# A four-stage graph network on one core: cross-partition maxima moved from GpSimd to TensorE and VectorE, the first graph's adjacency loads placed after its stacks, new planner constants

## The chip, the cores and the metric

The kernel runs on one core of one Trainium2 chip. The metric is the device time of one execution in microseconds. The time before is 1900.62 us, the median of 3 runs from 1898.87 to 1901.77. Engines are named as the profile names them: PE is TensorE's matmul side and PEld its weight load, DVE is VectorE, ACT is ScalarE, POOL is GpSimd, SP is SyncE, which issues all the DMAs here.

## What is computed

For each of 8 graphs of 1024 nodes with 128 features, four residual layers follow one another, each on `relu(layernorm(x))`, all with the same 1024x1024 adjacency:

```python
h = relu(layernorm(x)); x = x + L0(h, adj)   # 4-head attention masked by adj, projection, layernorm
h = relu(layernorm(x)); x = x + L1(h, adj)   # 3 steps of a gated graph network: A^T (h W), then a GRU cell
h = relu(layernorm(x)); x = x + L2(h, adj)   # per node the maximum over its first 25 neighbours, then a linear layer
h = relu(layernorm(x)); x = x + L3(h)        # 2 relational convolutions, edges where adj == 1
```

Two small numbers are needed on the way. L2 takes at most 25 neighbours of a node, so the kernel asks whether any node has more (`maxdeg`). It also asks, for each of the 8 tiles of 128 columns, how many neighbour slots its fullest node uses: six slots of every tile are done unconditionally, and a sorted table of what each tile needs beyond six drives a loop with run-time bounds. Both numbers are maxima over the 128 partitions.

## The kernel before, in words

A graph is 8 tiles of 128 nodes. Attention has 32 steps (tile by head): scores (L981), the mask with its row minimum on DVE (`masked`, L1295), the exponential on ACT (L782), eight PE transpositions (L991), two ACT copies (L793). After each fourth step `weigh` (L1005) sums a tile, and `close` takes that tile through a chain of small operations on DVE, ACT, PE and POOL: `y_add`, `y_stats`, `y_mean`, `x_scale`, then POOL's `rstd_y` (L689 and L692, the power -0.5), then DVE's `x_mid` (L1333), `x_stats`, `x_mean`, POOL's `rstd_a`, `shift_a` and ACT's `affine_a` (L735). Only after tile 7 can the state be turned and the first gather of the recurrence (L925) be finished. The recurrence has 3 layers of gathers and gates. L2 (`choose`) turns the adjacency with transposing DMAs after `limit` (L1400), counts (L1091), ranks, and then works through 48 slots per graph: one-hot on DVE (L1444), two matmuls per half on PE (`pick`, L1103 and L1104), one maximum per half on DVE (L1450). L3 (`convolve`) uses a second copy of the adjacency, `edge1`, which POOL makes from int32 tiles (L719); each tile has one buffer, so its next load (`raw1`, L617) waits for POOL.

POOL also does the two maxima over partitions, once each per graph: `max_all` (L704 to L707) and `count_all` (L709 to L712), each a `partition_all_reduce`. `max_all` feeds `limit`, which casts the value (L1404) and loads it into a register; `count_all` feeds `find_table` (L1430 to L1436).

**Order.** Every engine runs a fixed list, and an engine that waits lets nothing pass. The lists are made when the kernel is built. `Plan` (L62) holds every stage with its engine, a cost in us, what it needs, its PSUM turns and a due time. `Plan.ordered` (L75) simulates the engines and always starts the ready stage that can start soonest, the due time deciding among equals. The due times come from the constants at the top (`PERIOD`, `CHOOSE`, `TURN_EDGE` ... and `OFFSETS`), so work of neighbouring graphs is interleaved: while graph g is in its attention, the picks and convolutions of graph g-1 run beside it. The two reductions stand in the plan with a cost of 8 on POOL. PSUM banks are two rings, `a` with 4 banks and `b` with 3; picks, ranks, counts and convolutions take turns in `b`, and a bank is filled again only when its last user has drained it.

**The first graph.** SP issues the constants, the first two adjacency tiles into the two `raw` buffers, and then interleaves the 16 stack DMAs of 128 KB (`stack_head`, L619 to L624: four for each head, which put the parts of q and k in place) with more adjacency tiles of 512 KB (`raw_load`, L608 to L612). DVE turns each adjacency tile into a mask with `barred` (L1280 to L1287). The plan's needs say only this about these loads:

```python
if t >= 2:
    add("sp", 2.4, ("raw", g, t), ("barred", g, t - 2), lag=2.0, due=due)
add("dve", 0.6, ("barred", g, t), ("raw", g, t), ...)
```

`gate_hn` (L1059) is the first gate of a recurrent layer and needs, in layer 0, only the turned state.

Of the kernel before, what the change touches and what calls it, by code (L numbers as in the profile page):

```python
# [40 lines left out]
MOST_KEY = (SLOTS - FIXED) * 2 * TILES + 2 * TILES - 1  # L41
PERIOD, BEGIN, STEP, RECUR, LAYER = 233.6, 217.47, -1.56, 120.93, 41.94
CHOOSE, SLOT, CONVOLVE, SLACK = 167.03, 2.96, 100.99, 0.01
EDGE, EDGE1, RANK, TURN_EDGE = 117.08, -1024.64, -9.06, 344.7
LATE, RAW, TABLE = 3, 4, -685.4
OFFSETS = {"affine_d": 112.1, "average": 50.7, "b_T": -5.2, "barred": -32.8, "elu": -108.9, "exp": 111.3,
           "fold": -12, "gate_in": -164.1, "gather": 25.8, "h_add": 64.5, "keep": 38.7, "max": -19.5,
           "onehot": 89.3, "part_high": 8.8, "pick": -15.2, "project": -84.1, "rank": -1.4, "rank_T": -74.2,
           "raw": 34.2, "recip": 51.4, "scale": -6.3, "scores": -76, "shift_a": 33.1, "split": 27.5,
           "state_low": 76.5, "stats_b": 32.9, "tanh_r": 4, "turn_b": 70.3, "turn_d": 195.4, "turn_prob":  # L50
           -2.8, "turn_recip": 7.1, "v_keep": 30.8, "values": 16.4, "weigh": 71.6, "x_add": -15.9, "x_mid":
           -9.7, "x_scale": -124.7, "y_add": 9.7, "y_stats": -17.2}
RINGS = {"a": 4, "b": 3}
# [74 lines left out]
def plan_of():  # L128
# [61 lines left out]
    def attend(g):  # L190

        for s in range(STEPS):
            t, hd = s // HEADS, s % HEADS
            due = g * PERIOD + STEP * s
            if hd == 0:
                if t >= 2:
                    add("sp", 2.4, ("raw", g, t), ("barred", g, t - 2), lag=2.0, due=due)
                add("dve", 0.6, ("barred", g, t), ("raw", g, t),
                    *(each("turn_edge", g - 1) if t >= 2 else [("edge", g - 1, t)]), due=due)
            start = [*both("v_keep", g), *both("x_add", g - 1), *(("stack", g, i) for i in heads)]  # L200
            add("pe", 0.43, ("scores", g, s), *(start if s == 0 else [("masked", g, s - 1)]), due=due)
            add("dve", 1.14, ("masked", g, s), ("scores", g, s), ("barred", g, t), ("turn_prob", g, s - WINDOWS, 1), due=due)
            add("act", 1.13, ("exp", g, s), ("masked", g, s), due=due)
            for j in halves:
                add("pe", 0.455, ("turn_prob", g, s, j), ("exp", g, s), ("prob_T", g, s - 1, j), due=due)
                add("act", 0.48, ("prob_T", g, s, j), ("turn_prob", g, s, j), ("weigh", g, (s - RING) // HEADS, 1),
                    ("split", 0, LAYERS - 1), ("split_h", 0), due=due)
            if hd == HEADS - 1:
                for k in range(2):
                    add("pe", 1.07, ("weigh", g, t, k), *both("prob_T", g, s), ("y_add", g, t - 1), due=due)  # L210
                add("act", 1.13, ("edge", g, t), ("masked", g, s), *each("turn_edge", g - 1), due=due + EDGE)

    def close(g):

        for t in tiles:
            due = g * PERIOD + STEP * HEADS * (t + 1)
            add("dve", 0.09, ("recip", g, t), ("exp", g, HEADS * t + HEADS - 1), ("turn_recip", g, t - 2), due=due)
            add("pe", 0.36, ("turn_recip", g, t), ("recip", g, t), ("weigh", g, t, 1), due=due)
            add("act", 0.16, ("keep", g, t), ("turn_recip", g, t), ("output", g, t - 2), due=due)
# [13 lines left out]
        add("dve", 0.1, ("maxdeg", g), *each("edge", g), due=due + EDGE)  # L233
        add("pool", 8, ("max_all", g), ("maxdeg", g), due=due + EDGE)
        for j in halves:
# [9 lines left out]
    def recur(g):  # L245

        for l in range(LAYERS):
# [5 lines left out]
            for j in halves:  # L253
                at = (g, l, j)
                add("act", 0.5, ("u_high", *at), ("gather", g, l, 1), due=due)
                add("dve", 0.6, ("u_low", *at), ("u_high", *at), due=due)
                add("pe", 0.65, ("gate_hn", *at), ("state_low", *at), due=due,
                    turns=[(f"{g}.hn{l}_{j}", "a", ("hold_n", *at))])
# [25 lines left out]
    def choose(g):  # L284
# [15 lines left out]
        add("dve", 0.15, ("count_max", g), ("counts", g), due=due)  # L300
        add("pool", 8, ("count_all", g), ("count_max", g), due=due)
        add("dve", 0.47, ("table", g), ("count_all", g), due=due + TABLE)
        for i in range(TILES * FIXED):
# [79 lines left out]
def program(nc, A, out):  # L383
# [8 lines left out]
    with ctx:  # L392
# [91 lines left out]
        slots_f = sb("slots_f", [P, TILES], f32)  # L484
        slots_all = sb("slots_all", [P, TILES], f32)
# [4 lines left out]
        maxdeg_all = sb("maxdeg_all", [P, 1], f32)  # L490
        maxdeg_i = sb("maxdeg_i", [1, 1], i32)
# [33 lines left out]
        out_ready, y_added, beta_added = sem("out_ready"), sem("y_added"), sem("beta_added")  # L525
        maxdeg_found, maxdeg_ready, limited = sem("maxdeg_found"), sem("maxdeg_ready"), sem("limited")
        limit_step = [sem(f"limit_step{g}") for g in range(BATCH)]
# [4 lines left out]
        h_ready, high_ready, low_ready = sem("h_ready"), sem("high_ready"), sem("low_ready")  # L532
        slots_known, table_ready, onehot_ready = sem("slots_known"), sem("table_ready"), sem("onehot_ready")
        extra_ready = [sem(f"extra_ready{g}") for g in range(BATCH)]
# [13 lines left out]
        with nc.Block() as block:  # L548
# [105 lines left out]
            def _(pool):  # L654
# [48 lines left out]

                def max_all(g):  # L704
                    pool.wait_ge(maxdeg_found, g + 1)
                    nc.gpsimd.partition_all_reduce(maxdeg_all[:, :], maxdeg[:, :], P,
                                                   bass.bass_isa.ReduceOp.max).then_inc(maxdeg_ready, 1)  # L707

                def count_all(g):  # L709
                    wait_drained(pool, f"{g}.counts")  # L710
                    nc.gpsimd.partition_all_reduce(slots_all[:, :], slots_f[:, :], P,
                                                   bass.bass_isa.ReduceOp.max).then_inc(slots_known, 1)  # L712

                def edge1_tile(g, t):
                    if g and t == 0:
# [7 lines left out]
                        "rstd_d": rstd_of("d"), "rstd_y": rstd_tile("y"),  # L723
                        "rstd_a": rstd_tile("a"), "beta": beta, "max_all": max_all, "count_all": count_all,
                        "edge1": edge1_tile}
                for name, g, *at in ORDER:
# [175 lines left out]
            def _(pe):  # L902
# [182 lines left out]
                def counts(g):  # L1085
# [8 lines left out]
                    last.then_inc(full(turn), 1)  # L1094

                def rank(g, t, j):
                    turn = f"{g}.rank{t}_{j}"
# [84 lines left out]
                def turn_conv(g, c, j):  # L1182
# [6 lines left out]
                        "gate_z": gate_z, "turn_state": turn_state, "turn_b": turn_b,  # L1189
                        "counts": counts, "rank": rank, "pick": pick, "extra": extra, "pool": pool_half,  # L1190
                        "degree": degree, "turn_deg": turn_deg, "turn_d": turn_d, "relate": relate, "conv": conv,
# [7 lines left out]
            def _(dve):  # L1199
# [149 lines left out]
                def find_maxdeg(g):  # L1349
                    dve.wait_ge(edge_ready, TILES * (g + 1))  # L1350
                    nc.vector.tensor_reduce(maxdeg[:, :], outdeg[:, :], axis=AX.X, op=ALU.max).then_inc(maxdeg_found, 1)

                def alow_half(g, l, j):
                    dve.wait_ge(ahigh_ready, count(g, LAYERS, l) * HALVES + j + 1)
# [69 lines left out]
                def count_max(g):  # L1424
# [107 lines left out]
                def h_add(g, j):  # L1532
# [11 lines left out]
                        "limit": limit, "stats_b": stats_b, "shift_b": shift_of("b"), "blow": blow,  # L1544
                        "count_max": count_max, "table": find_table, "onehot": onehot_pair,
                        "max": max_half, "extra": extra, "pool_add": pool_add, "stats_d": stats_d,
# [41 lines left out]
```

## Time and profile before

| | us |
|---|---|
| median of 3 runs | 1900.62 (1898.87 to 1901.77) |
| the profiled execution, its own time | 1894.08 |
| span of its trace, first to last instruction | 1892.3 |
| PE busy | 1679.6 (89%) |
| DVE busy | 1542.5 (82%) |
| ACT busy | 1168.0 (62%) |
| POOL busy | 431.1 (23%) |
| mean granted TensorE clock | 0.963 |

Busy time is time in which at least one instruction of the engine was in flight. An engine that waits inside its list is not busy, and nothing behind the waiting instruction runs. "issue" as a releaser means that no recorded instruction of another engine ended the wait. 1.78 us of the execution lie outside the span.

### The profile page before, as it was taken

Reading aid. Unit: us, or ns where it says so; the run is one execution under the profiler, and the core shown is the slowest. Engines: PE = TensorE matmul, PEld = TensorE weight load, DVE = VectorE, ACT = ScalarE, POOL = GpSimd, SP = SyncE. Lnnn points to the kernel's source line nnn. Section 1 sums busy time; section 2 is a strip of 40 time slices with the busy share of each in tenths; the row PEclk is TensorE's granted clock in tenths of the full one; section 3 lists DMA queues with packets and bytes.
Section 4 is the critical chain, followed back from the end, with each engine's and each line's share of the span. In section 5 each row is a group of like instructions: output and inputs, shape, how many; then the busy total and the mean of one; then the engine's idle time right before and its main releaser. Section 6 shows DMA issues by size and latency. Waiting matters only on the chain. (4 is left out here: it accounts for less than half of the span.)

```text
span 1892.3 us, 37524 instructions
## 1 busy us (share of the span) xinstructions
PE 1679.6 (89%) x13369; PEld 952.6 (50%) x13369; DVE 1542.5 (82%) x3291; ACT 1168.0 (62%) x2193; POOL 431.1 (23%) x432
## 2 busy tenths in 40 slices
PE   3887699899999899899998999899998999898766
PEld 1553266355654466455663556545663556544213
DVE  4755699779988699788988799897997799885883
ACT  2975498267954489457973589556882588544202
POOL 3510001002610134101521035102430035101310
PEclk7998899899999899999998999999999999999998
DMA  8301420034200431105310341106310342002200
GB/s 224 100 13 31 82 68 13 23 62 120 89 29 7 101 123 46 34 17 133 104 40 12 75 134 62 35 2 141 106 35 23 66 114 68 2 2 46 66 23 12
DMA packets 123139, 117.41 MB, mean 62 GB/s; under 512 B 72384, under 2 KB 98240, under 8 KB 122944
## 3 DMA queue, kind: packets, MB, share of 16 engines
q1 hardware_dynamic: 122944, 114.85, 23.1%
q8 instruction: 117, 1.92, 0.4%
q14 instruction: 78, 0.64, 0.1%
HBM read 77.08 MB, written 4.19 MB: 43 GB/s over the span
## 5 line engine op out<-in xcount | busy, mean ns | idle before, releaser
L1450 DVE TENSOR_TENSOR uT<-uT,G 128x512 f32<-128x512 f32 x752 | 503.2, 677 | 34.5 <-PE G L1104 33.0
L1103 PE MATMUL G<-onehot,high 128*128 128x512 f16 x776 | 302.9, 390 | 80.6 <-DVE uT L1450 65.5
L782 ACT ACTIVATE masked<-masked,negmax 128x1024 f32<-128x1024 f32 x256 | 297.7, 1163 | 58.1 <-DVE negmax L1295 57.7
L991 PE MATMUL AB<-ident,masked 128*128 128x128 f32 x2048 | 313.3, 277 | 17.5 <-ACT probT L793 12.4
L793 ACT ACTIVATE probT<-AB 128x512 f32<-128x512 f32 x512 | 300.7, 606 | 36.8 <-PE AB L991 23.8
L991 PEld LDWEIGHTS AB<-ident,masked 128*128 128x128 f32 x2048 | 246.3, 142 | 116.9 <-issue 28.5
L1104 PE MATMUL G<-onehot,low 128*128 128x512 f16 x776 | 302.5, 390 | 0.0
L719 POOL TENSOR_SCALAR edge<-raw 128x1024 uint8<-128x1024 int32 x64 | 236.2, 3691 | 242.8 <-DMA raw<-in_adj_dram 136.3
L1295 DVE CUSTOM_DVE_ANT_0 masked<-AB,edge 128x1024 f32<-128x1024 f32 x192 | 233.4, 1216 | 10.1 <-PE AB L991 7.8
L981 PE MATMUL AB<-stack 128*128 128x512 f16 x512 | 155.4, 385 | 35.6 <-DVE negmax L1295 28.7
L1103 PEld LDWEIGHTS G<-onehot,high 128*128 128x128 f16 (+1 forms) x776 | 76.5, 99 | 200.8 <-issue 136.2
L1444 DVE TENSOR_SCALAR onehot<-edgeT,slotnum 128x2048 f16<-128x2048 f16 x192 | 147.5, 775 | 7.2 <-PE G L1104 4.7
L925 PE MATMUL AB<-edge,ahigh 128*128 128x512 f16 x384 | 148.5, 387 | 1.4 <-DVE alow L1267 0.8
L925 PE MATMUL AB<-edge,alow 128*128 128x512 f16 x384 | 147.6, 384 | 0.0
L1005 PE MATMUL O<-probT,v 128*32 128x128 f32 x4096 | 138.4, 276 | 0.0
L839 ACT ACTIVATE probT<-AB,half_b 128x512 f32<-128x512 f32 x120 | 80.6, 682 | 73.3 <-PE AB L1053 73.1
L1005 PEld LDWEIGHTS O<-probT,v 128*32 128x32 f32 x4096 | 104.0, 109 | 41.4 <-issue 39.1
L1053 PE MATMUL AB<-ahT,whh 128*128 128x512 f16 x432 | 118.1, 383 | 3.0 <-DVE ahT L1363 2.1
L1053 PE MATMUL AB<-attU,wgate 128*128 128x512 f16 x432 | 115.1, 381 | 3.6 <-issue 3.0
L925 PE MATMUL G<-edge,chigh 128*128 128x512 fp8e4 x256 | 99.3, 388 | 2.5 <-DVE clow L1267 2.1
L925 PE MATMUL G<-edge,clow 128*128 128x512 fp8e4 x256 | 99.0, 387 | 0.0
L1295 DVE CUSTOM_DVE_ANT_0 masked<-AB,barred_first 128x1024 f32<-128x1024 f32 x64 | 78.2, 1221 | 25.0 <-PE AB L981 22.3
(175 smaller groups left out, 2595.6 us busy)
## 6 DMA issues: line engine op xcount, KB each, us to landing
raw<-in_adj_dram SPq DMA_DIRECT2D x128, 512.0 KB, 3.7
stack<-probT SPq DMA_DIRECT2D x128, 128.0 KB, 2.6
ah<-in_x_dram SPq DMA_DIRECT2D x8, 512.0 KB, 4.1
ax<-in_x_dram SPq DMA_DIRECT2D x8, 512.0 KB, 4.5
out_dram<-hc SPq DMA_DIRECT2D x8, 512.0 KB, 6.3
edgeT<-edge SPq DMA_TRANSPOSE x64, 3.4
rows<-in_rows_dram SPq DMA_DIRECT2D x1, 320.0 KB, 3.7
probT<-in_wihT_dram SPq DMA_DIRECT2D x1, 192.0 KB, 3.5
```

The lines of the kernel that those rows point to most:

```text
L719: nc.gpsimd.tensor_scalar(edge1[:, t, :], raw1[:, :], 1.0, float(F8_ONE), op0=ALU.is_equal, op1=ALU.mult).then_inc(edge1_ready, 1)
L782: nc.scalar.activation(masked[:, s % WINDOWS, :], masked[:, s % WINDOWS, :], ACT.Exp, scale=-1.0, bias=negmax[:, s:s + 1], accum_out=rowsu ...
L793: nc.scalar.activation(probT[:, s % RING, half_tiles(j), :], in_tiles(PT[:, j, :]), ACT.Copy).then_inc(probT_ready[j], 1)
L925: last = nc.tensor.matmul(bank, part[:, t, :], mask[:, t, half(j)], start=(t == 0 and i == 0), stop=(t == TILES - 1 and i == 1))
L981: last = nc.tensor.matmul(S[:, half(j)], qs[:, hd, t * P:(t + 1) * P], ks[:, hd, half(j)], start=True, stop=True)
L991: last = nc.tensor.transpose(PT[:, j, t * P:(t + 1) * P], masked[:, s % WINDOWS, m * P:(m + 1) * P], ident[:, :])
L1005: last = nc.tensor.matmul(O[HEAD * hd:HEAD * (hd + 1), 0:P], v[:, m, HEAD * hd:HEAD * (hd + 1)], probT[:, (t * HEADS + hd) % RING, m, :], ...
L1053: last = nc.tensor.matmul(bank, w, src, start=(k == 0), stop=(k == len(passes) - 1))
L1103: nc.tensor.matmul(bank, high[:, t, :], hot[:, half(j)], start=True, stop=False)
L1104: return nc.tensor.matmul(bank, low[:, t, :], hot[:, half(j)], start=False, stop=True)
L1295: nc.vector.tensor_tensor_reduce(out=masked[:, s % WINDOWS, :], in0=S[:, :], in1=barred_of(s // HEADS), scale=-1.0, scalar=3.0e38, op0=ALU ...
L1450: nc.vector.tensor_tensor(uT[:, half(j)], uT[:, half(j)], wait_filled(dve, turn), op=ALU.max).then_inc(empty(turn), 1)
```

## The change

Both reductions leave POOL. A column of 128 maxima is turned into a row of PSUM by a PE transposition, and DVE takes the maximum along the row. For `maxdeg` that is one transposition (`turn_maxdeg`) and one DVE reduction, which writes the integer directly, so the cast of `limit` goes away. For the slot counts it is a transposition to 8 rows (`turn_counts`), a DVE reduction to a column of 8, and a second small transposition (`row_counts`) whose row `find_table` reads from PSUM. The three transpositions take three new turns of ring `b` per graph. In graph 0 the plan lets adjacency tiles 2 to 7 be loaded only after the last head's stack has been issued. `gate_hn` of layer 0 gets one more need, the last `weigh`. Two PE costs in the plan are raised, and all the planner's constants are new, so the lists of all engines are made anew.

```diff
-PERIOD, BEGIN, STEP, RECUR, LAYER = 233.6, 217.47, -1.56, 120.93, 41.94
-CHOOSE, SLOT, CONVOLVE, SLACK = 167.03, 2.96, 100.99, 0.01
-EDGE, EDGE1, RANK, TURN_EDGE = 117.08, -1024.64, -9.06, 344.7
-LATE, RAW, TABLE = 3, 4, -685.4
+PERIOD, BEGIN, STEP, RECUR, LAYER = 267.28, 253.75, -1.37, 71.46, 42.82
+CHOOSE, SLOT, CONVOLVE, SLACK = 193.02, 3.07, -633.5, 0.01
+EDGE, EDGE1, RANK, TURN_EDGE = 281.74, -1048.47, -36.37, 573.58
+LATE, RAW, TABLE = 3, 4, -259.94
...
@@ attend
-                    add("sp", 2.4, ("raw", g, t), ("barred", g, t - 2), lag=2.0, due=due)
+                    add("sp", 2.4, ("raw", g, t), ("barred", g, t - 2), *([] if g else [("stack", g, HEADS - 1)]), lag=2.0, due=due)
...
-                    add("pe", 1.07, ("weigh", g, t, k), *both("prob_T", g, s), ("y_add", g, t - 1), due=due)
+                    add("pe", 1.13, ("weigh", g, t, k), *both("prob_T", g, s), ("y_add", g, t - 1), due=due)
@@ close
-            add("pe", 0.36, ("turn_recip", g, t), ("recip", g, t), ("weigh", g, t, 1), due=due)
+            add("pe", 0.45, ("turn_recip", g, t), ("recip", g, t), ("weigh", g, t, 1), due=due)
...
-        add("pool", 8, ("max_all", g), ("maxdeg", g), due=due + EDGE)
+        add("pe", 0.15, ("turn_maxdeg", g), ("maxdeg", g), due=due + EDGE, turns=[(f"{g}.maxdeg", "b", ("max_all", g))])
+        add("dve", 0.2, ("max_all", g), ("turn_maxdeg", g), due=due + EDGE)
@@ recur
-                add("pe", 0.65, ("gate_hn", *at), ("state_low", *at), due=due,
+                add("pe", 0.65, ("gate_hn", *at), ("state_low", *at), *([("weigh", g, TILES - 1, 1)] if l == 0 else []), due=due,
@@ choose
-        add("pool", 8, ("count_all", g), ("count_max", g), due=due)
-        add("dve", 0.47, ("table", g), ("count_all", g), due=due + TABLE)
+        add("pe", 0.15, ("turn_counts", g), ("count_max", g), due=due, turns=[(f"{g}.counts_T", "b", ("count_all", g))])
+        add("dve", 0.2, ("count_all", g), ("turn_counts", g), due=due)
+        add("pe", 0.1, ("row_counts", g), ("count_all", g), due=due, turns=[(f"{g}.counts_row", "b", ("table", g))])
+        add("dve", 0.47, ("table", g), ("row_counts", g), due=due + TABLE)
@@ POOL
-                def max_all(g):
-                    pool.wait_ge(maxdeg_found, g + 1)
-                    nc.gpsimd.partition_all_reduce(maxdeg_all[:, :], maxdeg[:, :], P,
-                                                   bass.bass_isa.ReduceOp.max).then_inc(maxdeg_ready, 1)
-
-                def count_all(g):
-                    wait_drained(pool, f"{g}.counts")
-                    nc.gpsimd.partition_all_reduce(slots_all[:, :], slots_f[:, :], P,
-                                                   bass.bass_isa.ReduceOp.max).then_inc(slots_known, 1)
@@ PE
+                def turn_maxdeg(g):
+                    turn = f"{g}.maxdeg"
+                    pe.wait_ge(maxdeg_found, g + 1)
+                    nc.tensor.transpose(fill(turn)[0:1, 0:P], maxdeg[:, 0:1], ident[:, :]).then_inc(full(turn), 1)
+
+                def turn_counts(g):
+                    turn = f"{g}.counts_T"
+                    wait_drained(pe, f"{g}.counts")
+                    nc.tensor.transpose(fill(turn)[0:TILES, 0:P], slots_f[:, :], ident[:, :]).then_inc(full(turn), 1)
+
+                def row_counts(g):
+                    turn = f"{g}.counts_row"
+                    wait_drained(pe, f"{g}.counts_T")
+                    nc.tensor.transpose(fill(turn)[0:1, 0:TILES], slots_col[:, 0:1],
+                                        ident[0:TILES, 0:TILES]).then_inc(full(turn), 1)
@@ DVE
+                def max_all(g):
+                    turn = f"{g}.maxdeg"
+                    nc.vector.tensor_reduce(maxdeg_i[:, :], wait_filled(dve, turn)[0:1, 0:P], axis=AX.X,
+                                            op=ALU.max).then_inc(empty(turn), 1)
@@ limit
-                    dve.wait_ge(maxdeg_ready, g + 1)
-                    link(nc.vector.tensor_copy(maxdeg_i[:, :], maxdeg_all[0:1, :]))
+                    wait_drained(dve, f"{g}.maxdeg")
@@ DVE
+                def count_all(g):
+                    turn = f"{g}.counts_T"
+                    nc.vector.tensor_reduce(slots_col[:, :], wait_filled(dve, turn)[0:TILES, 0:P], axis=AX.X,
+                                            op=ALU.max).then_inc(empty(turn), 1)
+
                 def find_table(g):
-                    dve.wait_ge(slots_known, g + 1)
-                    link(nc.vector.tensor_scalar(slots_all[0:1, :], slots_all[0:1, :], -float(FIXED), 0.0, op0=ALU.add,
-                                                 op1=ALU.max))
-                    link(nc.vector.scalar_tensor_tensor(keys[:, :], slots_all[0:1, :], 2.0 * TILES, slotnum[0:1, 0:TILES],
+                    turn = f"{g}.counts_row"
+                    nc.vector.tensor_scalar(slots_row[:, :], wait_filled(dve, turn)[0:1, 0:TILES], -float(FIXED), 0.0,
+                                            op0=ALU.add, op1=ALU.max).then_inc(empty(turn), 1)
+                    wait_drained(dve, turn)
+                    link(nc.vector.scalar_tensor_tensor(keys[:, :], slots_row[:, :], 2.0 * TILES, slotnum[0:1, 0:TILES],
```

The constants in `OFFSETS` are all new as well and are left out here.

## Rows read from the trace of the kernel before

**Rows 1.** The page: busy time of each engine, and its share of the span.

```profile
PE 1679.6 (89%) x13369; PEld 952.6 (50%) x13369; DVE 1542.5 (82%) x3291; ACT 1168.0 (62%) x2193; POOL 431.1 (23%) x432
```

**Rows 2.** Windows between two reductions: length, then PE, PEld, DVE, ACT, POOL busy, PEclk, DMA.

```profile
333.30:547.80 214.50, 202.85 (x1644) 116.76 (x1636) 187.58 (x407) 144.66 (x273) 53.78 (x49) 0.98 0.26 67
...
1206.60:1419.60 213.00, 202.17 (x1668) 118.12 (x1666) 187.71 (x408) 145.36 (x275) 53.36 (x50) 0.98 0.27 68
```

**Rows 3.** Timeline of POOL, graph 5: start, us, instruction, [idle before it <- what ended it].

```profile
1113.47 0.39 POOL L711 PARTITION_ALL_REDUCE slots_all<-slots_f  x1 [7.73 <-issue]
1121.37 3.68 POOL L719 TENSOR_SCALAR edge<-raw 128x1024 uint8<-128x1024 int32 x1 [7.50 <-issue]
...
1206.55 0.38 POOL L706 PARTITION_ALL_REDUCE maxdeg_all<-maxdeg  x1 [6.09 <-issue]
1214.84 0.25 POOL L689 TENSOR_SCALAR rstd_y<-meanvar_y 128x1 f32<-128x1 f32 x1 [7.92 <-issue]
```

**Rows 4.** Timeline of DVE and PE beside that second reduction.

```profile
1204.21 0.17 DVE L1245 BATCH_NORM_AGGREGATE meanvar_y<-stats_y 128x2 f32<-128x6 f32 x1
...
1215.86 0.35 DVE L1333 SCALAR_TENSOR_TENSOR ax<-ah,rstd_y,ax 128x128 f32<-128x128 f32 x1 [6.12 <-issue]
...
1216.96 0.38 PE L1103 MATMUL G<-onehot,high 128*128 128x512 f16 x1 [2.74 <-DVE uT L1450]
```

**Rows 5.** Timelines: the longest and the shortest such stop of DVE, and graph 0.

```profile
129.88 0.18 DVE L1245 BATCH_NORM_AGGREGATE meanvar_y<-stats_y 128x2 f32<-128x6 f32 x1
...
140.62 0.35 DVE L1333 SCALAR_TENSOR_TENSOR ax<-ah,rstd_y,ax 128x128 f32<-128x128 f32 x1 [6.10 <-POOL rstd_y L692]
...
342.20 0.35 DVE L1333 SCALAR_TENSOR_TENSOR ax<-ah,rstd_y,ax 128x128 f32<-128x128 f32 x1 [6.87 <-issue]
...
1644.06 0.35 DVE L1333 SCALAR_TENSOR_TENSOR ax<-ah,rstd_y,ax 128x128 f32<-128x128 f32 x1 [4.65 <-POOL rstd_y L692]
```

**Rows 6.** Windows of 30 us that begin at a `max_all`: graph 0 and graph 5.

```profile
130.00:160.00 30.00, 18.75 (x139) 9.13 (x137) 9.35 (x36) 8.72 (x16) 5.55 (x11) 0.77 0.06 18
...
1205.00:1235.00 30.00, 25.20 (x172) 12.05 (x171) 21.03 (x45) 8.21 (x15) 4.08 (x9) 0.89 0.14 40
```

**Rows 7.** Timeline of graph 0: SP's issues, PE's first scores, DVE's masks, ACT.

```profile
24.20 2.67 SPq L623 DMA_DIRECT2D stack<-probT  x4
...
28.73 1.03 PE L981 MATMUL AB<-stack 128*128 128x512 f16 x2 [5.18 <-DMA stack<-probT]
...
34.03 2.74 SPq L623 DMA_DIRECT2D stack<-probT  x4
...
41.43 0.69 DVE L1286 TENSOR_SCALAR edge<-raw 128x1024 bf16<-128x1024 int32 x1 [3.89 <-DMA raw<-in_adj_dram]
42.04 1.22 DVE L1295 CUSTOM_DVE_ANT_0 masked<-AB,barred_first 128x1024 f32<-128x1024 f32 x1
...
51.69 1.23 DVE L1295 CUSTOM_DVE_ANT_0 masked<-AB,barred_first 128x1024 f32<-128x1024 f32 x1 [0.39 <-PE AB L981]
```

**Rows 8.** Windows of graph 0 (columns as in rows 2).

```profile
20.00:40.00 20.00, 4.00 (x12) 1.37 (x10) 8.47 (x15) 2.56 (x5) 4.45 (x1) 0.65 0.79 191
...
42.00:125.00 83.00, 67.14 (x839) 46.14 (x840) 58.33 (x133) 77.15 (x147) 31.86 (x29) 0.97 0.26 83
```

**Rows 9.** Groups by line and shape: count | busy us, mean ns of one | idle before, releasers.

```profile
L1333 DVE SCALAR_TENSOR_TENSOR ax<-ah,rstd_y,ax 128x128 f32<-128x128 f32 x64 | 23.1, 361 | 60.0 <-issue 42.9 <-POOL rstd_y L692 16.5 <-DVE ah L1325 0.6
...
L1426 DVE TENSOR_REDUCE slots_f<-G 128x8 f32<-128x64 f32 x8 | 1.8, 219 | 2.0 <-PE G L1091 2.0
...
L1404 DVE CAST maxdeg_i<-maxdeg_all 1x1 int32<-1x1 f32 x8 | 1.1, 138 | 8.7 <-PE AB L925 4.5 <-issue 4.1
L1351 DVE TENSOR_REDUCE maxdeg<-outdeg 128x1 f32<-128x8 f32 x8 | 1.1, 134 | 1.0 <-ACT edge L800 1.0
```

**Rows 10.** The same view for PE's transpositions.

```profile
L991 PE MATMUL AB<-ident,masked 128*128 128x128 f32 x2048 | 313.3, 277 | 17.5 <-ACT probT L793 12.4 <-ACT masked L782 4.8
```

**Rows 11.** Who waited for whom: us in total, times, longest us.

```profile
PE G L1103 <- DVE uT L1450: 65.5, 59, 4.2
```

More of the change, by code:

```diff
@@ L41 @@
 MOST_KEY = (SLOTS - FIXED) * 2 * TILES + 2 * TILES - 1
-PERIOD, BEGIN, STEP, RECUR, LAYER = 233.6, 217.47, -1.56, 120.93, 41.94
-CHOOSE, SLOT, CONVOLVE, SLACK = 167.03, 2.96, 100.99, 0.01
-EDGE, EDGE1, RANK, TURN_EDGE = 117.08, -1024.64, -9.06, 344.7
-LATE, RAW, TABLE = 3, 4, -685.4
[L46 to L52, printed above, removed]
+PERIOD, BEGIN, STEP, RECUR, LAYER = 267.28, 253.75, -1.37, 71.46, 42.82
+CHOOSE, SLOT, CONVOLVE, SLACK = 193.02, 3.07, -633.5, 0.01
+EDGE, EDGE1, RANK, TURN_EDGE = 281.74, -1048.47, -36.37, 573.58
+LATE, RAW, TABLE = 3, 4, -259.94
+OFFSETS = {"affine_b": 5.4, "d_T": 10.6, "dhigh": 3.8, "exp": 63, "fold": -23.2, "gate_hn": 7.1, "gate_in":
+           -302.2, "gather": 67.4, "max": -52.9, "onehot": 75.9, "output": 28.1, "pick": -6.2, "pool": 37.7,
+           "prob_T": -110.3, "project": -94, "rank": 29.5, "raw": 8.6, "recip": 31.6, "scale": -66.5,
+           "scores": -274.7, "shift_a": 41.4, "state_low": 15, "turn_b": 114.6, "turn_prob": 14.9,
+           "turn_recip": -167.9, "values": 11.7, "weigh": 74.3, "weights": -64.6, "x_mean": -91.1, "x_scale":
+           -65.8, "y_add": -43.9, "y_mean": 32.1}
 RINGS = {"a": 4, "b": 3}
@@ L484, in program @@
         slots_f = sb("slots_f", [P, TILES], f32)
-        slots_all = sb("slots_all", [P, TILES], f32)
+        slots_col = sb("slots_col", [TILES, 1], f32)
+        slots_row = sb("slots_row", [1, TILES], f32)
         keys = sb("keys", [1, TILES], f32)
@@ L489, in program @@
         maxdeg = sb("maxdeg", [P, 1], f32)
-        maxdeg_all = sb("maxdeg_all", [P, 1], f32)
         maxdeg_i = sb("maxdeg_i", [1, 1], i32)
@@ L525, in program @@
         out_ready, y_added, beta_added = sem("out_ready"), sem("y_added"), sem("beta_added")
-        maxdeg_found, maxdeg_ready, limited = sem("maxdeg_found"), sem("maxdeg_ready"), sem("limited")
+        maxdeg_found, limited = sem("maxdeg_found"), sem("limited")
         limit_step = [sem(f"limit_step{g}") for g in range(BATCH)]
@@ L532, in program @@
         h_ready, high_ready, low_ready = sem("h_ready"), sem("high_ready"), sem("low_ready")
-        slots_known, table_ready, onehot_ready = sem("slots_known"), sem("table_ready"), sem("onehot_ready")
+        table_ready, onehot_ready = sem("table_ready"), sem("onehot_ready")
         extra_ready = [sem(f"extra_ready{g}") for g in range(BATCH)]
@@ L723, in _ @@
                         "rstd_d": rstd_of("d"), "rstd_y": rstd_tile("y"),
-                        "rstd_a": rstd_tile("a"), "beta": beta, "max_all": max_all, "count_all": count_all,
-                        "edge1": edge1_tile}
+                        "rstd_a": rstd_tile("a"), "beta": beta, "edge1": edge1_tile}
                 for name, g, *at in ORDER:
@@ L1189, in _ @@
                         "gate_z": gate_z, "turn_state": turn_state, "turn_b": turn_b,
-                        "counts": counts, "rank": rank, "pick": pick, "extra": extra, "pool": pool_half,
+                        "turn_maxdeg": turn_maxdeg, "turn_counts": turn_counts, "row_counts": row_counts, "counts": counts, "rank": rank, "pick": pick, "extra": extra, "pool": pool_half,
                         "degree": degree, "turn_deg": turn_deg, "turn_d": turn_d, "relate": relate, "conv": conv,
@@ L1544, in _ @@
                         "limit": limit, "stats_b": stats_b, "shift_b": shift_of("b"), "blow": blow,
-                        "count_max": count_max, "table": find_table, "onehot": onehot_pair,
+                        "max_all": max_all, "count_max": count_max, "count_all": count_all, "table": find_table, "onehot": onehot_pair,
                         "max": max_half, "extra": extra, "pool_add": pool_add, "stats_d": stats_d,
```

## The prediction

> **What bounds the kernel now.** I began with the busy shares. PE leads with 89% and DVE follows with 82% [rows 1], and the windows between two reductions show the steady state that these averages hide: an interval of 214.50 us has PE busy for 202.85 and DVE for 187.58 [rows 2]. So PE bounds a steady graph, and only some 11.7 us of an interval (214.50 - 202.85) are idle on it. Whatever the change frees on POOL can pay only where PE or DVE stands still for it. The timeline of POOL comes next. The reduction itself is short, 0.38 us, but there is nothing on POOL for 6.09 us ahead of it and for 7.92 us behind it: from 1200.46, the end of the instruction before, to 1214.84 the queue passes nothing else [rows 3]. Behind it waits rstd_y of a late tile, whose mean was there at about 1204.4 (1204.21 + 0.17), and DVE's x_mid waits for that at the head of its own list until 1215.86; DVE stands still for 6.12 us, and then PE, whose picks need DVE to drain their banks, for 2.74 [rows 4]. The same stop is there in all eight graphs, from 4.65 to 6.87 us long [rows 5]; the eight add up to 47.1 us, which is nearly all of the 60.0 us that x_mid waits in the whole run [rows 9].
>
> The second place is the start. In graph 0 DVE's list has four masks of adjacency tiles ahead of the first masked step. The first scores are issued at 28.73 and done at about 29.8 (28.73 + 1.03), but the fourth of these masks waits for its load until 41.43, and the first step runs at 42.04 [rows 7]. All engines stand: PE is busy for 4.00 us of the 20 from 20 to 40 us, and its clock is 0.65 on the mean [rows 8]. From 42 to 125 us ACT is busy for 77.15 of 83 us [rows 8], so attention there runs as fast as ACT lets it, and what the start loses is never made up.
>
> **The change, part by part.**
>
> *Adjacency tiles after the stacks (graph 0 only).* Four loads (tiles 2 to 5, one instruction of 512 KB each) leave their places between the 16 stack issues, and tiles 6 and 7 were behind them already. Their masks depend on them, so the plan can no longer put these ahead of the first step. The first step could run at 29.8 in place of 42.04, 12.2 us earlier. It does not all arrive: head 3's stack is issued from 34.03 to 36.77 [rows 7]. Without the three loads between (about 0.6 us each, 1.8 in all) that ends near 35.0. Head 0's stack was usable 1.9 us after its last issue (28.73 - 26.87) [rows 7]; I allow twice that, since tile loads follow, and the fourth step runs near 39. The fifth ran at 51.69 [rows 7] and can follow at about 41.2, one masked operation and its scores later. That is 10.5 us. Tile 2 is issued behind the stacks at about 35 and is needed at the ninth step, at some 50 us, so its load is covered; if DMA is slower than that, tile 2 is what comes late next. On SP the moved issues now stand behind the stacks and ahead of the raw1 loads of edge1; POOL waits there for loads anyway, and graph 0's edge1 is needed only after its recurrence. I take -10.5. Bounds: -12.2, and 0 if something else of the new list is put ahead of the first step.
>
> *max_all off POOL.* Eight times POOL's queue is open: rstd_y follows its mean at once. What goes is the stop on DVE. In graph 0 nothing else is there to do: in the 30 us from 130 PE is busy for 18.75 and DVE for 9.35 [rows 6], and x_mid at 140.62 [rows 5] would have run at about 131.4 (its mean was there at 130.06 [rows 5], and rstd_y takes 1.0 us from its start at 1214.84 to x_mid's at 1215.86 [rows 3, 4]; I give it 1.3), so -9. In graphs 1 to 7 the bound is either DVE's stop (41 us over seven, 5.9 each) or what PE stands idle in the window: 30 - 25.20 = 4.8 us [rows 6], with a clock of 0.89, which on busy time is some 1 us more. I take 5.5 each, -38.5. Together -47.5. Bounds: -79 (the whole delay of x_mid, 10 us in each of the seven, from 1205.7 to 1215.86 in graph 5, if all else waited for this chain), and -9, if in the steady graphs the next wait of the same chain takes all of it. That wait is the chain itself, x_stats, rstd_a, shift_a, affine_a, the turn and the first gather: it stays, and is late next.
>
> The Trainium skill (GPSIMD Engine Reference, Instruction dispatch) states that the first call of a freshly loaded kernel pays about 6 us to bring in its code. [...] By the page's figure alone the hold would be estimated at 6.4 us, x_mid would hardly have waited, and this term would be near 0; the trace decides.
>
> *count_all off POOL.* POOL is shut from 1105.74 to 1121.37 for the count [rows 3], and edge1's tiles with their serial loads start later by that much; the rstd_y of the next graph's first tiles queue behind them. Of x_mid's 60.0 us of waiting 12.9 are not those of the eight stops [rows 9]; I take half of this, -6. Bounds: -13 and 0. edge1 itself is needed only when the degrees are counted, well into the attention, so it is covered.
>
> *The new work.* Per graph three PE transpositions: 313.3 us for 2048 of them is 0.15 us each [rows 10], 3 x 8 x 0.15 = 3.7 us on PE. DVE gets two reductions of 128 elements in a row. The nearest rows are 134 ns for 8 elements and 219 ns for 64 [rows 9]; along that line it would be about 0.32 us for 128, so 0.64 per graph less the cast of 0.14 [rows 9]: 4 us in all, but DVE has 27 us of slack in an interval. I take PE's, rounded up to +4. Bounds: +2 and, with the added waits below, +13 (24 turns at 0.55 us, half of the 1.1 us that a pick waits on the mean when it waits for DVE [rows 11]). The added waits: turn_maxdeg waits on PE for DVE's maxdeg, turn_counts and row_counts for DVE's reductions, and each holds up whatever PE has next; DVE's three drains wait for PE in turn. Each needs only a short operation that the plan has put ahead, with work between.
>
> *gate_hn after the last weigh.* It costs nothing: in graphs 0 and 5 both weighs of the last tile already run ahead of it. The raised costs only shape the order.
>
> *The new order.* The lists can't be read off constants, and no row shows them. From below: the steady intervals keep 11.7 - 4.8 = 6.9 us of PE idle time [rows 2, 6] that a better order could still take, six times, -41. From above: it may open one stop per graph as long as the one that goes, +47. I take 0, in the middle, since no row of before is nearer to either end.
>
> Sum: -10.5 - 47.5 - 6 + 4 = -60. The profiled execution took 1894.08, so 1834.1; it lies 6.5 us below the median of the runs, which I add: **1840** (1840.6).
>
> **The rivals.**
>
> *A. More comes back.* With POOL's holds gone the plan's 8 us no longer misjudge 14 (6.09 + 0.38 + 7.92 = 14.4), the engines meet where the plan says, and half of the remaining idle time of PE goes: 0.5 x 41 = 20 us more, 1820; all of it gives 1799. For it: PE is the bound and its work does not change. Against it: part of that idle time is the serial entry of the recurrence and the ends of the convolutions.
>
> *B. The stop is given back.* PE bounds the steady graphs, and in graphs 1 to 7 the picks that DVE does earlier only bring its next wait forward. Then the steady term is near a quarter, -10, and the sum -10.5 - 9 - 10 + 4 = -25.5: 1875. For it: PE is 95% busy there [rows 2]. Against it: PE is seen idle right behind the stop.
>
> *C. Slower: PE stands in line for the new turns.* There are three banks in ring b. Each new turn is drained by a short DVE operation in DVE's fixed list, and until then one bank in three is missing to the picks, while PE, waiting at a turn for DVE, passes neither picks nor attention. The picks' longest wait for DVE is 4.2 us [rows 11]; at that price 24 turns cost 101 us, and the sum is -64 + 101 = +37, 1938. It decides from 64 / 24 = 2.7 us a turn. Against it: the 59 waits of today are 1.1 us on the mean.
>
> *D. The loads don't move the start.* The two first adjacency tiles and edge1's still share the DMA engines with the stacks, or another DVE stage takes the masks' place: the first term is lost, 1851. This is within my own range.
>
> **How the numbers follow.** The forecast (1826 to 1856, D in it) has 0.50, A 0.24, B 0.15, C 0.07; 0.04 is left for a change that nets nothing, where the new order loses what the holds give. A measurement of this kernel can tell about 0.2% (4 us) from no change. Faster by more than that: 0.50 + 0.24 + 0.15 and a part of the rest, 0.90; within it 0.03; slower 0.07. The range takes in most of A and nearly all of B: 1802 to 1876.
>
> **What would show it.** Right: POOL has no gap around maxdeg, x_mid waits less than 15 us in all, and the first masked step comes near 30 us with the fifth near 41; the steady interval is near 207 us with PE still near 202 busy. DVE's new reductions take 0.2 to 0.35 us, and waits of PE for the new turns are short. Wrong: the first masked step still near 40 us; a new long stop per graph, on whatever line, near the entry of the recurrence; or PE busy time that changes by more than 10 us, which this account does not have.

## The result, and the profile after

The kernel after takes 1814.34 us (median of 4 runs, 1809.94 to 1819.46) against 1899.8 before, now the median of 4 runs; the ratio is 0.955 with a 95% interval of 0.9518 to 0.9582. That is 85.5 us less. The forecast was 1840, the range 1802 to 1876. Its profiled execution took 1819.46 us, that of before 1894.08, so the two traces lie 74.6 us apart and not 85.5; the rest is spread between executions. The page of after, busy time of each engine:

```profile
PE 1662.0 (91%) x13393; PEld 947.1 (52%) x13393; DVE 1538.8 (85%) x3299; ACT 1168.2 (64%) x2193; POOL 435.9 (24%) x416
```

PE has 24 instructions more than in [rows 1] and is yet busy for 17.6 us less; DVE is busy for 3.7 us less. So of the 74.6 us between the traces 57.0 are PE's idle time (212.7 us before, 155.7 after) and 17.6 its busy time. The mean clock rose from 0.963 to 0.978, and a matmul of the picks takes 380 ns on the mean where it took 390, which over 1552 of them is most of the 17.6 us. A window of after, from POOL's addition of beta (`ax<-ax,rows`) in one graph to that in the next (columns as in [rows 2]):

```profile
1049.77:1255.48 205.71, 200.03 (x1673) 117.28 (x1673) 187.70 (x410) 145.34 (x274) 55.08 (x48) 1.00 0.27 70
```

It is 206 us long where [rows 2] have 213 and 214.5, with 6 us idle on PE where they have 11, and at the full clock. Single intervals differ by 12 to 14 us within either run, so here are all six from graph 1's addition of beta to graph 7's, first before, then after:

```profile
225.53:1519.83 1294.30, 1215.24 (x9891) 705.04 (x9890) 1127.40 (x2441) 868.98 (x1637) 293.07 (x286) 0.98 0.24 63
```

```profile
218.16:1463.06 1244.90, 1201.24 (x9925) 700.58 (x9924) 1127.31 (x2452) 870.57 (x1641) 299.11 (x274) 0.99 0.25 66
```

The mean interval is 207.5 us in place of 215.7: 5.9 us less idle on PE (13.2 to 7.3) and 2.3 us less busy. The end of the attention in graph 5 of after, POOL and DVE:

```profile
1164.29 0.38 POOL L691 TENSOR_SCALAR rstd_y<-meanvar_y 128x1 f32<-128x1 f32 x1 [3.46 <-DVE meanvar_y L1252]
...
1165.41 0.35 DVE L1340 SCALAR_TENSOR_TENSOR ax<-ah,rstd_y,ax 128x128 f32<-128x128 f32 x1 [0.82 <-POOL rstd_y L694]
```

and the window of 30 us there, to be held against the second of [rows 6]:

```profile
1155.00:1185.00 30.00, 29.56 (x202) 14.33 (x203) 26.60 (x55) 13.62 (x24) 4.50 (x8) 1.00 0.10 33
```

Now POOL waits for DVE, not DVE for POOL. The reciprocal root follows its mean within a microsecond, x_mid is held up for 0.82 us where [rows 4] have 6.12, and PE is busy for 29.56 of 30 us instead of 25.20. The groups of after by line and shape:

```profile
L1340 DVE SCALAR_TENSOR_TENSOR ax<-ah,rstd_y,ax 128x128 f32<-128x128 f32 x64 | 24.2, 378 | 8.0 <-POOL rstd_y L694 5.8 <-DVE ah L1332 0.8
...
L1443 DVE TENSOR_REDUCE slots_col<-G 8x1 f32<-8x128 f32 x8 | 2.2, 273 | 0.0
L1090 PE MATMUL G<-ident,maxdeg 128*1 128x128 f32 x8 | 2.2, 272 | 0.0
L1362 DVE TENSOR_REDUCE maxdeg_i<-G 1x1 int32<-1x128 f32 x8 | 2.2, 272 | 0.0
L1100 PE MATMUL G<-ident,slots_col 8*1 8x8 f32 x8 | 1.3, 165 | 0.0
L1448 DVE TENSOR_SCALAR slots_row<-G 1x8 f32<-1x8 f32 x8 | 1.2, 148 | 0.5 <-PE G L1100 0.5
```

x_mid's waiting fell from 60.0 us [rows 9] to 8.0. The new reductions take 0.27 us each, and the idle time ahead of the new work is 0.5 us in the whole run: PE and DVE find the other's half done when they reach it. PE's picks wait for DVE's maxima for 32.6 us, at most 1.7 at a time, where [rows 11] have 65.5 and 4.2.

The start of graph 0 after, DVE's first five masked steps:

```profile
28.90 1.23 DVE L1302 CUSTOM_DVE_ANT_0 masked<-AB,barred_first 128x1024 f32<-128x1024 f32 x1 [4.15 <-PE AB L972]
...
31.65 1.23 DVE L1302 CUSTOM_DVE_ANT_0 masked<-AB,barred_first 128x1024 f32<-128x1024 f32 x1 [1.51 <-PE AB L972]
...
37.84 1.23 DVE L1302 CUSTOM_DVE_ANT_0 masked<-AB,barred_first 128x1024 f32<-128x1024 f32 x1 [4.96 <-PE AB L972]
...
43.85 1.22 DVE L1302 CUSTOM_DVE_ANT_0 masked<-AB,barred_first 128x1024 f32<-128x1024 f32 x1
...
46.20 1.23 DVE L1302 CUSTOM_DVE_ANT_0 masked<-AB,barred_first 128x1024 f32<-128x1024 f32 x1 [1.13 <-PE AB L972]
```

The first step runs 13.1 us earlier than in [rows 7] (28.90 against 42.04), but the fifth only 5.5 us earlier (46.20 against 51.69). Two things took the rest. The third step waits 4.96 us for scores whose stack shared the queue with a load of edge1:

```profile
28.62 0.59 SPq L619 DMA_DIRECT2D raw<-in_adj_dram  x1
```

and ahead of the fourth DVE's list has tile 2's mask, which waits for its load:

```profile
43.24 0.69 DVE L1293 TENSOR_SCALAR edge<-raw 128x1024 bf16<-128x1024 int32 x1 [4.17 <-DMA raw<-in_adj_dram]
```

### The profile page after: what moved, and what is told of

The parts are those of the page before. It is cut to its first block and busy times, and to the rows that moved or that the text cites. A ratio compares the mean times of both kernels' runs of the same rounds, so it can differ in the third digit from the quotient of the medians.

```text
span 1817.7 us, 37518 instructions
## 1 busy us (share of the span) xinstructions
PE 1662.0 (91%) x13393; PEld 947.1 (52%) x13393; DVE 1538.8 (85%) x3299; ACT 1168.2 (64%) x2193; POOL 435.9 (24%) x416
## 5 line engine op out<-in xcount | busy, mean ns | idle before, releaser
L1110 PE MATMUL G<-onehot,high 128*128 128x512 f16 x776 | 295.1, 380 | 41.4 <-DVE uT L1467 32.6
L784 ACT ACTIVATE probT<-AB 128x512 f32<-128x512 f32 x512 | 304.9, 606 | 33.6 <-PE AB L982 27.0
L1111 PE MATMUL G<-onehot,low 128*128 128x512 f16 x776 | 294.5, 380 | 0.0
L1302 DVE CUSTOM_DVE_ANT_0 masked<-AB,edge 128x1024 f32<-128x1024 f32 x192 | 233.1, 1214 | 17.1 <-PE AB L982 14.9
L691 POOL TENSOR_SCALAR rstd_y<-meanvar_y 128x1 f32<-128x1 f32 x64 | 30.0, 469 | 288.7 <-DVE meanvar_y L1252 288.5
```

The lines of the kernel that those rows point to most:

```text
L784: nc.scalar.activation(probT[:, s % RING, half_tiles(j), :], in_tiles(PT[:, j, :]), ACT.Copy).then_inc(probT_ready[j], 1)
L1110: nc.tensor.matmul(bank, high[:, t, :], hot[:, half(j)], start=True, stop=False)
L1111: return nc.tensor.matmul(bank, low[:, t, :], hot[:, half(j)], start=False, stop=True)
L1302: nc.vector.tensor_tensor_reduce(out=masked[:, s % WINDOWS, :], in0=S[:, :], in1=barred_of(s // HEADS), scale=-1.0, scalar=3.0e38, op0=ALU ...
```

## The experiments

All ratios are to runs of the kernel before on the same chip; microseconds are worked out from the ratio and 1900. The kernel after was measured once, as 0.955, and not beside the experiments, so a figure against after, or against another experiment, is a difference of two ratios and good to some 7 us either way.

**Only the hold of max_all, the order of before** (e1_max_copy):

```diff
-  nc.gpsimd.partition_all_reduce(maxdeg_all[:, :], maxdeg[:, :], P, bass.bass_isa.ReduceOp.max)
+  nc.gpsimd.tensor_scalar(maxdeg_all[:, :], maxdeg[:, :], 0.0, None, op0=ALU.add)
```

> The kernel before with every list unchanged; only POOL's max_all is an ordinary copy of each partition's own value instead of the reduction over partitions (the maximum over partitions is left out; the value stays under 25 either way, so limit does the same). Theory 1 (the hold itself costs, whatever the order): DVE's eight stops of 47.1 us in all go, and the time falls by 35 to 50 us from 1900, to 1850 to 1865. Rival (the order was written around the hold and PE is the bound, so that most is given back at the next wait): it falls by under 20 us, above 1880, and the rest of the 85 us is the new order's.

Measured: 0.9736 (0.9702 to 0.977), 50 us faster, at the upper edge of what theory 1 asked for (35 to 50; the median of 1847.9 lies 2 us beyond its 1850). PE, DVE and ACT run the same lists as before, so this is the hold and nothing else. Its group of x_mid:

```profile
L1333 DVE SCALAR_TENSOR_TENSOR ax<-ah,rstd_y,ax 128x128 f32<-128x128 f32 x64 | 22.2, 347 | 12.9 <-issue 6.4 <-POOL rstd_y L692 5.7 <-DVE ah L1325 0.6
```

60.0 - 12.9 = 47.1 us of waiting are gone, the sum of the eight stops to the tenth, and the time fell by about as much.

**Both holds, the order of before** (e9_both_plain): as above, and for the counts

```diff
-  nc.gpsimd.partition_all_reduce(slots_all[:, :], slots_f[:, :], P, ...)
+  for t in range(TILES):
+      last = nc.gpsimd.memset(slots_all[0:1, t:t + 1], 7.0 if t in sevens else 6.0)
```

> The kernel before with every list unchanged and both reductions on POOL replaced by short ordinary POOL instructions: the copy of the run with max_all as a copy, and for the slot counts eight memsets with the values that the maxima have for these inputs (the maxima over partitions are left out; limit and the extra rounds do the same as before). Theory A (in the order of before, the count's hold is covered, as no mask waits for its load there): within 8 us of the run with the copy alone, 1840 to 1850. Theory B (it costs in this order as in the order after, where it cost 62 us): below 1825, and then the new constants add nearly nothing to what the holds give.

Measured: 0.9675 (0.965 to 0.9699), 62 us faster. The count's hold is worth the difference, 12 us by the ratios, some 4 to 19. That is nearer to theory A (within 8 us, 1840 to 1850; the median is 1842.4) than to theory B. x_mid waits for 6.3 us in all, 6.6 less than in the run above.

**The new instructions, the old constants** (e2_ops_old_constants): after's functions and stages, the new need of `gate_hn` too, with `PERIOD` to `OFFSETS` and the costs of before, graph 0's loads as before, and

```diff
+OFFSETS = {"turn_counts": 50, "count_all": 50, "row_counts": 50, ...
```

> Both reductions moved to PE and DVE, but the planner's constants and costs of before, adjacency loads as before (only the three small stages of the slot counts get a due time 50 us later). Theory 1 (the holds are most of the gain): about 1900 - 50 to 60 = 1840 to 1850. Rival (the new constants are most of it): 1870 to 1900.

Measured: 0.9799 (0.9767 to 0.9832), 38 us faster. Between the theories: 24 us of what the two holds give (62) are lost again, with x_mid waiting only 8.4 us. Something else than the holds costs here: either the new instructions with their turns, or the lists made anew, with `gate_hn`'s need. The next two runs bear on this.

**The lists made anew, without the new instructions** (e10_lists_remade): the run with both reductions plain, and

```diff
-  add("pool", 8, ("max_all", g), ...)      add("pool", 8, ("count_all", g), ...)
+  add("pool", 1.5, ("max_all", g), ...)    add("pool", 1.5, ("count_all", g), ...)
```

> The same instructions as in the run with both reductions plain, but the plan is told 1.5 us for each in place of 8, with the old constants, so that the lists are made anew. Theory (the constants fit one set of costs, and any new list made from them is worse): 20 to 35 us slower than that run. Rival (costs nearer to the truth make a list at least as good): within 5 us of it or faster.

Measured: 0.9842 (0.9814 to 0.987), 32 us slower than with the lists of before (0.9675), as the theory had it, though each instruction is the same and the plan's 1.5 us is nearer than 8 to what the two take (0.22 us for the copy, 0.29 for the eight memsets).

**The new work twice** (e11_new_work_twice): in each new turn

```diff
+  nc.tensor.transpose(bank[0:1, P:2 * P], maxdeg[:, 0:1], ident[:, :])
   nc.tensor.transpose(bank[0:1, 0:P], maxdeg[:, 0:1], ident[:, :]).then_inc(full(turn), 1)
```

and likewise for the other two transpositions and the two reductions.

> The kernel after with its lists unchanged, and every new transposition and every new reduction done twice within its turn (24 more transpositions on PE, 16 more reductions on DVE, none of them used). The prediction's price: +4 us, 1818. Rival C of the prediction (the turns are expensive, as PE and DVE wait for each other inside them): 10 us or more.

Measured: 0.9555 (0.9533 to 0.9578) against 0.955 of after, 1 us, within the noise of some 7, which leaves room for the prediction's +4 but not for the 10 us or more of rival C. What a turn's bank costs while it is taken, which is the larger part of rival C, is not doubled by this run; there the short waits at the new turns in the trace of after speak against C.

**The new constants, the reductions back on POOL** (e3_new_constants_reductions_on_pool):

```diff
-  add("pe", 0.15, ("turn_maxdeg", g), ...)   add("pe", 0.15, ("turn_counts", g), ...) ...
+  add("pool", 8, ("max_all", g), ...)        add("pool", 8, ("count_all", g), ...)
```

> The kernel after with both reductions back on POOL as before, all its constants, costs and the placing of the loads kept. Theory 1: most of the gain is lost, some 1814 + 50 to 60 = 1865 to 1875. Rival (order): it stays under 1845.

Measured: 1.007 (1.0045 to 1.0095), 13 us slower than before. Both theories miss: all of the gain is gone and more. With the reductions on POOL the new constants are worth nothing.

**The hold of max_all put back into after, lists unchanged** (e4_after_with_max_hold):

```diff
+  def hold(g):
+      pool.wait_ge(maxdeg_found, g + 1)
+      nc.gpsimd.partition_all_reduce(held[:, 0:1], maxdeg[:, :], P, ...).then_inc(held_done, 1)
```

> The kernel after with its lists unchanged and its own maxima in use, plus one partition_all_reduce of maxdeg per graph in POOL's list where the plan has maxdeg, whose result nobody reads. Theory 1: the hold costs here what its removal gave, 1814 + 35 to 50 = 1850 to 1865, with a stop of DVE at x_mid in every graph. Rival: the new order has the last tiles' chain elsewhere, and it costs under 20 us.

Measured: 0.9929 (0.9907 to 0.9951), 72 us slower than after. More than theory 1 had. Its POOL and DVE:

```profile
1190.36 0.38 POOL L722 PARTITION_ALL_REDUCE held<-maxdeg  x1 [5.52 <-issue]
1198.20 0.25 POOL L693 TENSOR_SCALAR rstd_a<-meanvar_a 128x1 f32<-128x1 f32 x1 [7.47 <-issue]
...
1199.17 0.16 DVE L1362 SCALAR_TENSOR_TENSOR shift_a<-meanvar_a,rstd_a 128x1 f32<-128x1 f32 x1 [8.76 <-POOL rstd_a L696]
```

The same two gaps as in [rows 3], but in six of the eight graphs the list has another instruction behind them, an rstd_a, and in graph 5 DVE's stop is 8.76 us where it was 6.12. In the whole run DVE waits for rstd_a for 57.3 us where after has 3.5, and at x_mid for 26.7 where after has 8.0: 72.5 us more, about the 72 that the run lost. The price of a hold depends on what the list has put behind it. The plan did not know of this one at all, where before it reckoned with 8 us.

**The hold of the counts put back into after, lists unchanged** (e7_after_with_count_hold): the same, after `count_max`.

> The kernel after with its lists unchanged, plus one partition_all_reduce of the slot counts per graph in POOL's list where the plan has count_max; nobody reads its result. Theory 1 (the prediction's: edge1 and the loads behind it are late, but covered): 0 to 13 us slower, 1820. Rival (POOL's late start of edge1 pushes the rstd_y of the first tiles in every graph, and the order after has less slack): over 25 us slower, above 1840.

Measured: 0.9892 (0.9866 to 0.9917), 65 us slower than after. The rival's time came, but not by its mechanism: x_mid waits 8.1 us in all. DVE's waits of this run, and then the timeline of POOL, SP and DVE:

```profile
DVE edge L1303 <- DMA raw<-in_adj_dram: 50.9, 7, 8.4
```

```profile
1102.47 3.68 POOL L713 TENSOR_SCALAR edge<-raw 128x1024 uint8<-128x1024 int32 x1 [7.06 <-issue]
...
1106.17 0.33 SPq L621 DMA_DIRECT2D raw<-in_adj_dram  x1
...
1107.04 0.58 SPq L616 DMA_DIRECT2D raw<-in_adj_dram  x1
...
1113.08 1.46 DVE L1303 TENSOR_SCALAR edge<-raw 128x1024 bf16<-128x1024 int32 x1 [8.31 <-DMA raw<-in_adj_dram]
```

POOL's edge1 tile is late, so SP waits at the next load of edge1 (L621) until 1106.17, and behind it in SP's list stands the load of the attention's own tile (L616). Its mask comes 8.31 us late on DVE, and the same wait, 6.8 to 8.4 us long, is there in graphs 1 to 6, 46.9 us in all; the seventh of the waits above is the one of graph 0's start, which after has too. The hold runs from POOL through SP's queue to DVE. The other 18 of the 65 us are not traced.

**The loads alone** (e5_loads_alone, the one line of `attend` in the kernel before) and **after without them** (e6_after_without_loads_need).

> The kernel before with only the new need of graph 0's adjacency loads; the lists of all engines are made anew from the old constants. Theory 1 (the prediction's): the first masked step moves from 42 to about 30 us and the fifth by 10.5, and the whole by about as much, to 1890. Rival (as the trace of after suggests: the stacks still share the queue with loads of edge1, and what is won is partly lost by the ninth step): 3 to 6 us, 1895; and the lists made anew may move it by some more us either way.

> The kernel after without the new need of graph 0's adjacency loads, all else kept. Theory 1: 10.5 us slower than after, 1825. Rival: 3 to 6 us slower, 1818 to 1820.

Measured: 0.9964 (0.9948 to 0.9981), 7 us faster than before; and 0.9598 (0.9578 to 0.9618), 9 us slower than after, which may be 2 to 17. Both lie between the theories: the loads' new place is worth 7 to 9 us. The lists are made anew in both, so part of either figure may be theirs.

**The plan told the truth about the hold** (e8_plan_says_14): 14.4 in place of 8 in both POOL stages of before.

> The kernel before with the reductions still on POOL, but with 14.4 us as their cost in the plan in place of 8; constants as before. Theory (the plan misjudged the hold and other work could have been put ahead of x_mid): 10 to 30 us faster, 1870 to 1890, as DVE's list has other work before x_mid. Rival (the chain itself is what waits, or the old constants fit only the old costs): within 10 us of 1900 or slower.

Measured: 0.9946 (0.9926 to 0.9966), 10 us faster, at the border of the two. Knowing the hold helps far less than not having it.

**The start ordered further** (e12_start_reordered):

```diff
-  ("edge1", g, t - 1) if t else ("edge1", g - 1, TILES - 1), lag=2.0,
+  ("edge1", g, t - 1) if t else ("edge1", g - 1, TILES - 1), *([("stack", g, HEADS - 1)] if g == 0 and t >= 2 else []), lag=2.0,
...
   add("dve", 0.6, ("barred", g, t), ("raw", g, t),
+      *([("masked", 0, 4 * t - 4)] if g == 0 and t >= 2 else []),
```

> The kernel after, with two more needs in graph 0's plan: the edge1 loads from tile 2 on also stand behind the last stack, and the mask of tile t from 2 on stands behind the masked step 4t - 4, so that DVE does not wait for a load ahead of a step that is ready. Theory (the rest of the start's predicted 10.5 us was lost to the edge1 load between the stacks and to the mask of tile 2): 3 to 6 us faster than after, 1809. Rival (edge1's loads, now later, or the lists made anew cost as much): within 2 us or slower.

Measured: 0.9492 (0.947 to 0.9513), median 1807.3 us: 11 us faster than after by the two ratios (some 4 to 18), and the fastest kernel here. The middle of this is more than the 3 to 6 that were expected; its lower end is not. Its SP queue and its fourth and fifth masked steps:

```profile
25.76 8.95 SPq L625 DMA_DIRECT2D stack<-probT  x14
...
37.75 1.22 DVE L1302 CUSTOM_DVE_ANT_0 masked<-AB,barred_first 128x1024 f32<-128x1024 f32 x1 [1.39 <-PE AB L972]
...
39.69 1.23 DVE L1302 CUSTOM_DVE_ANT_0 masked<-AB,barred_first 128x1024 f32<-128x1024 f32 x1 [0.70 <-PE AB L972]
```

No load stands between the stacks any more, and no mask ahead of a ready step. The fifth step runs at 39.69, 6.5 us before after's; maxdeg of graph 0 is found at 116.02 us in place of 123.67 (7.7 earlier), so most of the 11 us seems to be the start. (The first line shows 14 of the 16 stack issues, as its window begins at the third.)

## Why the prediction was right or wrong

**What bounds it.** PE bounds the steady graphs, and most of the gain is its idle time, as said. But the prediction named PE busy time that changes by more than 10 us as a sign of being wrong, "which this account does not have", and it changed by 17.6. It had priced the clock at "some 1 us" a window. The picks became faster on the mean, from 390 to 380 ns, and with the holds alone gone (e9) they take 381 and 380 and PE is busy for 1666.1 us, 13.5 less than before. How it comes about can be seen in graph 5 of before. PE stands from 1214.2 to 1216.96, its clock was at 1.00 in the 5 us before that, and from 1217 to 1225 it is near the lower of its two levels (columns as in [rows 2]):

```profile
1217.00:1220.00 3.00, 2.52 (x8) 1.02 (x8) 2.18 (x10) 0.97 (x2) 1.74 (x4) 0.56 0.00 0
1220.00:1225.00 5.00, 3.42 (x12) 1.82 (x13) 4.84 (x11) 1.76 (x4) 1.11 (x2) 0.58 0.02 3
```

A pick there takes 0.63 us in place of 0.38 (1218.89, L1103). From 1225 the clock is at 1.00 again. So this stop of PE costs twice, once as idle time and once in the slower matmuls behind it. How much of this the forecast's 5.5 us a graph already held cannot be told; the forecast had no term of its own for it.

**max_all, -47.5.** The mechanism and the size held: -50 with the order untouched (e1).

**count_all, -6.** The sign held. The size measured is -12, and -4 to -19 takes in the -6; x_mid's own share, 12.9 to 6.3 us, is what the prediction had. The prediction called edge1 covered and did not follow the hold through SP's list, where edge1's loads stand ahead of the attention's. In the order of before DVE's masks wait for no load behind the start of graph 0, so there this path costs nothing; put into the order after, the hold costs 65 us (e7).

**The loads, -10.5.** Measured -7 to -9 (e5, e6). The first step came when forecast (28.90 against 29.8). The fifth did not: the list kept one load of edge1 between the stacks and put tile 2's mask ahead of the fourth step. The prediction had named "if DMA is slower than that, tile 2 is what comes late next", but placed its mask at the ninth step; with both mended the fifth step runs at 39.69 (e12), close to the 41.2 that it gave.

**The new work, +4.** Doubling it cost 1 us (e11), and the noise does not exclude 4.

**The new order, 0.** This is the step that failed. The terms measured one by one on the order of before give -62 - 7 = -69, and the whole is -85.5: 17 us more, with the new work already paid. With the intervals of the three ratios that is 8 to 25 us. It is the worth of all that was not measured by itself: the new constants, the two raised costs, `gate_hn`'s need. Their place can be read from one POOL instruction per graph, the addition of beta (`ax<-ax,rows`), in the run with both holds gone and in after: between graphs 1 and 7 there are 1254.9 us (222.89 to 1477.75) against 1244.9 (218.16 to 1463.06), 10 us less, and from graph 7's to the end of the span 365.5 (1843.2 - 1477.75) against 354.6 (1817.7 - 1463.06), 11 less. Nearly all of the second lies ahead of graph 7's slot counts (219.3 against 209.3 us to there), so the last graph's attention and recurrence seem to be packed more tightly. Counted by the slot counts in place of beta the parts are 13 and 6, so only the sum is firm. These two, with 5 us earlier at graph 1's beta, are the 25 us between the runs' spans.

"I take 0, in the middle" also hid something else: with the old constants the lists made anew for the new costs are 24 and 32 us slower than the lists of before with the same holds gone (e2, e10), so without new constants the reductions' move gave 38 us (e2); with the loads an estimate is 45 (38 + 7), and not 85. This is not so for every change of the plan: two other runs with lists made anew from the old constants lost nothing, e5 with the loads' need (7 us faster) and e8 with 14.4 in place of 8 (10 us faster).

**The rivals.** A came nearest by its number, 1820, but not by its mechanism. It wanted half of the idle time that the forecast leaves on PE gone, so some 3.5 us of 6.9 per interval left; 7.3 are left. Its reason was that the plan would no longer misjudge the hold; e8 shows that this knowledge alone is worth 10 us. B fell with e1. C fell with the result, which is faster, and with PE's waits at the new turns, which come to under 5 us in the whole trace of after, weight loads included; D fell with e5, where the loads' place does move the time. The slower side was not empty: the same constants with the reductions on POOL are 13 us slower than before (e3).

**Still open:** why lists made anew from the old constants lose 24 and 32 us in two runs and nothing in two others, which of the constants carries the better packing, and how much of the 11 us of e12 is the list made anew behind the start.

## What to carry to other kernels

In a kernel with a fixed list for each engine, price an instruction by the time for which it shuts its queue, and follow what stands behind it through every queue that waits for it, the DMA queue too. The same 14 us per graph cost 50 us in an order whose plan reckoned with 8 of them and 72 in one that did not know of them, and 12 or 65 for a second hold. Planner constants that were tuned for one set of costs may cost more than a change gives: here it was 24 and 32 us in two of four cases. Tune again before judging the change.

## What the runs showed of the hardware that was not expected

A reduction over partitions that takes 0.38 us by its record shuts POOL's queue for 14 us on the mean, 12.8 to 14.9 at the eight `max_all` of before. There the gap ahead of it is 5.5 to 6.4 us and the one behind it, which is the longer of the two, 6.8 to 8.3. No instruction in the trace fills either, and no run shows what they are. An ordinary POOL instruction in its place (e1) takes 0.22 us and has neither: what then holds up the next rstd_y, 2.8 to 3.8 us in the first four graphs, is its mean on DVE.

A stop of 2.74 us of PE was followed by some 8 us at a granted clock of 0.56 to 0.58, in which a pick took 0.63 us in place of 0.38. In the 30 us from a `max_all` the clock was 0.77 and 0.89 on the mean [rows 6], in after's window of graph 5 1.00.
